# A Walsh-Hadamard layer on eight cores: GpSimd gathers the first transform's stationary operands one step ahead

## The edit

Ahead of step i (i from 1 to 31) GpSimd copies the step's eight image pieces, each 128 columns with a stride of 256 elements between them, into the tile `gathered`, where the elements of a piece lie side by side. The copy waits until the first transform of the step before has ended. fwd_w of step i waits for the copy and takes its stationary operands from the tile; step 0 of each image takes them from the image as before. There is one such tile. The moving operand is a contiguous copy, `wht_low`, of the part of `wht_full` that was used.

```diff
+        gathered = sb("gathered", [P, 2, 2 * 2, P])
...
+        step_gathered = sem("step_gathered")
...
+        def gather_step(engine, b, i):
+
+            engine.wait_ge(*in_psum(b, "fwd_w", i - 1))
+            engine.tensor_copy(gathered.rearrange("p o m r -> p m o r"), mixed[:, :, 2 * i:2 * i + 2, :]
+                               ).then_inc(step_gathered, 1)
...
                             for q in range(ROW_UNITS - SLOTS, ROW_UNITS):
                                 pe.wait_ge(*in_sbuf(b, "mix", q))
+                        else:
+                            pe.wait_ge(step_gathered, b * (STEPS - 1) + i)
                         for o in range(2):
                             for f in range(2):
                                 for t in range(2):
                                     at = W * f + P * t
-                                    mm = pe.matmul(psum[:, bank + o, at:at + P], mixed[:, 2 * t + f, 2 * i + o, :],
-                                                   k["wht_full"][:, 0, 0:P], start=True, stop=True)
+                                    rows_of = mixed[:, 2 * t + f, o, :] if i == 0 else gathered[:, o, 2 * t + f, :]
+                                    mm = pe.matmul(psum[:, bank + o, at:at + P], rows_of,
+                                                   k["wht_low"][:, :], start=True, stop=True)
...
                             second = over[:, i % 2, 2 * W:]
                             pool.tensor_tensor(second, second, k["thr"][:, :], ALU.subtract).then_inc(over_made, 1)
+                    if step + 1 < STEPS:
+                        gather_step(pool, b, step + 1)
                 if b + 1 < batch:
...
-            "wht_full": sb("wht_full", [P, 2, W]),
+            "wht_low": sb("wht_low", [P, P]),
```

More of the change, by code:

```diff
@@ L138, in modes @@
         inv_w = sb("inv_w", [P, W])
+        wht_full = sb("wht_full", [P, 2, W])
         rows = sb("rows", [P, 4, 512])
@@ L166, in modes @@
         loads = [
-            (mix_sign[:, :], a["k_mix_sign"]), (t["wht_full"][:, :, :], a["k_wht"]),
+            (mix_sign[:, :], a["k_mix_sign"]), (wht_full[:, :, :], a["k_wht"]),
             (t["group"][:, :], a["k_group"]), (inv_w[P - NY:, :], a["k_inv_w"]), (t["inv_h"][:, :], a["k_inv_h"]),
@@ L361, in make_constants @@
                                   ).then_inc(const_made, 1)
-                dve.tensor_copy(t["wht"][:, :, :], t["wht_full"][:, :, :])
+                dve.tensor_copy(t["wht"][:, :, :], wht_full[:, :, :])
+                dve.tensor_copy(t["wht_low"][:, :], wht_full[:, 0, 0:P])
                 for n in range(X_BUFS - SHARED):
```

## The program it belongs to

```python
x = fourier_layer(x)      # 16 x 16 modes, 1x1 convolution, GELU, group norm
f = fwht(fwht(x, axis=-1), axis=-2)                    # over w, then over h
f = jnp.einsum('oc,bchw->bohw', Wq, f)                 # quaternion 1x1 convolution
f = jnp.sign(f) * jnp.maximum(jnp.abs(f) - T, 0.0)
y = ifwht(ifwht(f, axis=-1), axis=-2) + x              # inverse over w, then over h
```

## Baseline

| what | value |
|---|---|
| median of three runs | 1152.88 us (1147.09 to 1153.23) |
| profiled execution, span of the slowest core | 1149.3 us |
| spans of the eight cores | 1136.6 to 1149.3 us |
| busy PE / VectorE / ScalarE / GpSimd | 983.3 / 601.3 / 573.8 / 197.0 us |
| L711 (fwd_w), PE, 1024 matmuls | 229.2 us busy |
| L745 (inv_w), L729 (inv_h), 1024 each | 144.6 and 137.0 us busy |
| L718 (fwd_h), 256 matmuls | 75.3 us busy |
| L699 (channel mix), 1024 matmuls | 144.2 us busy |
| chain that ended last | PE 55% of the span, DMA 12%; L711 alone 19% |

### Profiler output for the unedited kernel

The page is one execution under the profiler, slowest core; times in us unless marked ns, Lnnn a source line. Parts: engine busy times, 40 slices in busy tenths (PEclk is TensorE's granted clock), DMA queues, the critical chain, the costliest instruction groups (busy, mean ns, idle before and its releaser), DMA issues.

```text
span 1149.3 us, 18480 instructions; the slowest of 8 cores (1136.6 to 1149.3 us)
## 1 busy us (share of the span) xinstructions
PE 983.3 (86%) x7876; PEld 846.9 (74%) x7876; DVE 601.3 (52%) x778; ACT 573.8 (50%) x699; POOL 197.0 (17%) x82
## 2 busy tenths in 40 slices
PE   3778803569969979999999999997997999999997
PEld 1333303456549979999999996556996999999997
DVE  0211111325545546676767687444564667676767
ACT  0212201227657635556666565557653556665654
POOL 0000111000000003223232343000001322323231
PEclk9999957779987877889999999998786889999999
DMA  8999999859969931333343457995981233334334
GB/s 227 293 273 269 235 203 198 174 119 205 207 139 233 246 107 58 127 110 135 126 139 124 136 158 185 209 206 141 238 225 36 94 128 116 138 124 135 127 132 147
DMA packets 87809, 190.28 MB, mean 166 GB/s; under 512 B 11152, under 2 KB 14640, under 8 KB 85680
## 3 DMA queue, kind: packets, MB, share of 16 engines
q1 hardware_dynamic: 77376, 170.87, 54.3%
q0 software_dynamic: 4224, 16.78, 7.4%
q10 hardware_dynamic: 6128, 1.45, 0.7%
HBM read 120.64 MB, written 68.44 MB: 165 GB/s over the span
## 4 chain that ended last, share of the span: by engine, by line
PE 55%; DMA 12%; ACT 5%; DVE 5%; issue 1%; SPq 1%; ACTq 0%; DVEq 0%
PE psum L711 19%; PE psum L745 10%; PE psum L729 10%; DMA normed<-image 6%; PE psum L718 6%; PE psum L661 6%; DMA over<-x 4%; ACT image L757 3%; PE psum L632 3%; PE psum L699 2%; DMA sign<-x 1%; ACT image L805 1%; DVE along_w L960 1%; ACT along_w L825 1%; DVE resid L987 1%
## 5 line engine op out<-in xcount | busy, mean ns | idle before, releaser
L863 POOL TENSOR_TENSOR over<-over,thr 128x1024 f32<-128x1024 f32 x62 | 164.9, 2660 | 730.9 <-ACT over L821 730.9
L711 PEld LDWEIGHTS psum<-wht_full,image 128*128 128x128 f32 x1024 | 231.5, 311 | 7.8 <-issue 4.6
L711 PE MATMUL psum<-wht_full,image 128*128 128x128 f32 x1024 | 229.2, 382 | 4.2 <-DVE image L944 4.2
L960 DVE TENSOR_TENSOR along_w<-psum,along_w 128x1024 fp32r<-128x1024 f32 x64 | 78.4, 1224 | 171.0 <-ACT along_w L825 171.0
L699 PE MATMUL psum<-mix,image 128*128 128x128 f32 x1024 | 144.2, 316 | 11.7 <-DVE image L944 6.6
L699 PEld LDWEIGHTS psum<-mix,image 128*128 128x128 f32 x1024 | 142.7, 230 | 12.9 <-DVE image L944 7.7
L745 PE MATMUL psum<-wht,along_h 128*128 128x256 f32 x1024 | 144.6, 296 | 7.0 <-DVE along_h L1000 7.0
L745 PEld LDWEIGHTS psum<-wht,along_h 128*128 128x128 f32 x1024 | 133.9, 205 | 8.4 <-DVE resid L987 6.7
L729 PE MATMUL psum<-wht,freq 128*128 128x256 f32 x1024 | 137.0, 289 | 0.0
L729 PEld LDWEIGHTS psum<-wht,freq 128*128 128x128 f32 x1024 | 131.3, 198 | 0.5 <-issue 0.4
L825 ACT ACTIVATE along_w<-psum 128x1024 fp32r<-128x1024 f32 x64 | 65.7, 1027 | 130.3 <-PE psum L711 130.3
(11 more groups left out here) (70 smaller groups left out, 1022.5 us busy)
## 6 DMA issues: line engine op xcount, KB each, us to landing
image<-x SPq DMA_DIRECT2D x16, 2048.0 KB, 28.1
resid<-normed SPq DMA_DIRECT2D x63, 512.0 KB, 3.7
y<-resid SPq DMA_DIRECT2D x63, 512.0 KB, 2.8
normed<-image SPq DMA_DIRECT2D x24, 1024.0 KB, 10.4
xin<-x SPq DMA_DIRECT2D x80, 256.0 KB, 7.3
image<-w_re POOLq DMA_DIRECT2D x4, 2048.0 KB, 21.0
image<-w_im POOLq DMA_DIRECT2D x4, 2048.0 KB, 22.5
over<-x SPq DMA_DIRECT2D x32, 256.0 KB, 7.4
```

The source lines that it names most:

```text
L711: mm = pe.matmul(psum[:, bank + o, at:at + P], mixed[:, 2 * t + f, 2 * i + o, :], k["wht_full"][:, 0, 0:P], start=True, stop=True)
L863: pool.tensor_tensor(both, both, k["thr"][:, :].unsqueeze(1).broadcast_to([P, 2, 2 * W]), ALU.subtract).then_inc(over_made, 1)
L960: dve.tensor_tensor(along_w[:, 1, :], psum_of("fwd_w"), along_w[:, 0, :].bitcast(FP32), ALU.subtract).then_inc(copied[slot], 1)
```

## Timing with the edit

Run time went up by 1.0%.

The changed kernel takes 1163.4 us in the median of 4 runs (1161.76 to 1164.95), against 1152.7 us for the kernel before beside it: ratio 1.0103, 95% interval 1.0072 to 1.0134. It is slower by 1%, not faster by 6% as forecast. The times of kernels given here are medians over all their runs; the ratios and intervals leave out the runs in which one die was slower at a lower clock.

A forecast was written before the change was run, and what follows sets the result against it. The prediction took TensorE, without a gap in the steps, to bound the kernel. A saving of 1.1 us in each of 62 steps, 68 us off 1152.88, gave 1085 us, range 1064 to 1112.

The forecast's parts named there:

- The stride of the stationary operands is what makes the first transform slow.: First transform (L711): operands 256 elements apart cost 214 ns a matmul against 134; removing the stride saves 1.1 us on average.
- forecast 2.3: First transform at a low clock: falls from 3.42 to 16 x 0.142 = 2.3 us, 1.1 us less.
- the saving of 1.6 us that was forecast: First transform at the full clock: 108 ns a matmul would make it 1.7 us, 1.6 us less.
- TensorE has no gap, so its saving is the kernel's: 62 x 1.1 = 68 us.: Steps of each image: four transforms back to back, 8.74 us, alone fill the chain; 68 us comes off 1152.88.
- VectorE comes close to its limit with 5.7 us of work a step: VectorE at the full clock: 56.57 us busy in 80, 5.7 us a step, close to the limit; average saving counted as 1.1.
- The copy takes 0.7 us, perhaps 2, and fits behind the subtraction.: GpSimd: copy of 512 elements per partition behind a 2.66 us subtraction fits in a step; TensorE should not wait.
- The way to the other side was a copy of 6 us that also slows VectorE, 1185 us.: GpSimd's strided copy takes 6 us, slows VectorE; step near 9 us, kernel near 1185 us; chance of slower 0.04.
- The chance of 0.04: Whole kernel: the forecast's chance that the change is slower, beside 0.93 for faster and 0.03 for no change.

## Review

### Why the forecast of a gain failed

The main cause: an instruction of GpSimd and one of VectorE that reads two inputs from SBUF run one after the other, and with the copy on GpSimd it is VectorE that waits, in all but the first and last steps of an image. Two VectorE instructions of a step are of this kind. The freq subtraction (L950, the second fp32r part of the thresholded result) goes from 1.24 to 3.07 us, and the sign product (L972, the product with the sign) from 1.24 to 1.92 us. VectorE then has no idle time, and a step takes 8.56 us, against about 8.1 us (full clock) to 8.7 us (low clock) before. With 61 of the 62 copies left out the kernel took 1099.6 us against 1141.2 of the kernel before. With the copy made, but the first transform reading the image as before, it took 1166.0 against the same 1141.2. With all the copies made and used, and only their order to VectorE fixed by two waits (the subtraction of T behind the freq subtraction, the copy behind the sign product), it took 1131.0 against 1161.8 for the change itself.

The copy is not alone in this. With 61 of the 62 copies left out, the freq subtraction still took 2.17 us mean on the four cores that had the full clock in the steps, and 1.24 us on the slowest core, at 0.81 of the clock. So at the full clock the shorter first transform by itself puts the freq subtraction behind GpSimd's subtraction of T in every second step, and such a step takes 7.9 us, not 7.0.

Step by step:

- *The stride of the stationary operands is what makes the first transform slow.* Right, and shown: with contiguous operands in 31 of 32 steps it went from 229.2 us to 140.8 for both images, and with the stride put back, all else kept, it took 228.8 us again. Per step it fell from 3.42 us to 2.13 at the low clock (forecast 2.3). At the full clock it fell from 3.56 us to 1.95, by the records of the timelines, the saving of 1.6 us that was forecast.
- *TensorE has no gap, so its saving is the kernel's: 62 x 1.1 = 68 us.* The saving was there, about 88 us of the first transform's busy time. It counts while TensorE ends the chain, and the chain had passed to VectorE. With all but one copy left out, TensorE was again without a gap on the core that set the end, and the kernel 42 us faster than the kernel before.
- *VectorE comes close to its limit with 5.7 us of work a step*, and TensorE was still taken to set the step. This is the step that failed. 5.7 us was its work with no waits inside its instructions. They took 8.5 us, since 2.1 us of the freq subtraction and 0.7 us of the sign product were waits for GpSimd, recorded as busy time of VectorE. The engines had been treated as independent while both are busy.
- *The copy takes 0.7 us, perhaps 2, and fits behind the subtraction.* The tile takes 1024 elements per partition, not the 512 that I counted. Where the copy met none of the two instructions it took 1.92 to 2.08 us (all 62 copies with the order fixed), and with its own waits in the change 2.91 us mean. GpSimd had the time for it, and TensorE's wait for it was nothing in the first trace of the change and 1.5 us in all in the second. The fit on GpSimd was not the question; beside which VectorE instruction it runs was.
- *The way to the other side was a copy of 6 us that also slows VectorE, 1185 us.* VectorE was slowed, but by a copy of about 2 us and by the subtraction of T; the length of 6 us was not needed. The chance of 0.04 rested on that length.

The Trainium skill's page "SBUF — State Buffer", section "Who interferes with whom", states that a VectorE instruction with two SBUF inputs contends with a GpSimd instruction that reads SBUF, and that the one that issues first holds the shared port pair for its whole length. The traces agree: the freq subtraction, begun 0.17 us after GpSimd's subtraction, ended 1.09 us behind its end, and VectorE's along_w subtraction, with one input in PSUM, kept its 1.21 us beside the copy.

What stays open: the fixed order (1131.0 us) and the copy on ScalarE instead of GpSimd (1091.1 us against 1141.2 of the kernel before) were each tried alone, so what the best placement would give is not known. Nor is it shown how much of the loss comes from the meetings that the shorter first transform brings without the copies.

### What to carry to other kernels

Before work goes to GpSimd, list VectorE's instructions with two inputs in SBUF and ask which of them it will run beside; one of the two can wait for the other, and the profile counts that wait as busy time, so busy shares do not show it. An instruction with one input in PSUM is the one to run it beside, and a wait that seems needless can fix that order: two of them were worth 31 us here. When the bound engine is relieved, compute the next engine's loop with these waits in it, as a phase between two engines can flip and stay flipped.

### What the runs showed of the hardware

- The exclusion works to the whole instruction: VectorE's 1.2 us instruction lasted 3.30 us when it started 0.17 us behind GpSimd's, and GpSimd's copy, 1.92 to 2.08 us where it met none, lasted 3.08 behind VectorE's. The waits appear as busy time of the one that waits.
- A stride of 1024 bytes between float32 elements costs on three engines. For 128x1024 elements GpSimd's copy took 1.03 us contiguous and 2.05 us strided (median with the order fixed); ScalarE's took 1.05 us (its freq copy) and 2.12. Sixteen of TensorE's pairs of weight load and matmul took 3.56 us strided at the full clock (timeline of the kernel before), and 1.95 us contiguous (timeline after).
- The strided weight loads did not follow TensorE's clock: the first transform's 16 took 3.42 us where the granted clock was 0.81 on average and 3.40 at 1.0, in the chain of the kernel before. The two inverse transforms went from 2.14 and 2.13 to 1.93 and 1.89 us. The chain at the full clock:

```profile
1008.42 3.40 PE psum L711 x16
1011.82 1.93 PE psum L745 x16
1013.74 1.89 PE psum L729 x16
```
